# A factorised-interaction tower on eight cores: the first chunk's layouts made by TensorE, three split slots for four, and layer 2 in one fp32 product

### What is the reference?

```python
e = stack([tbl_0[ids[:, 0]], ..., tbl_31[ids[:, 31]]], axis=1)
h = x = e
for i, (W, b) in enumerate(((W0, b0), (W1, b1), (W2, b2))):   # O = 128, 128, 1
    z = einsum('bhd,bmd,ohm->bod', h, x, W.reshape(O, H, F))
    z = relu(z + b[None, :, None])
    if i < 2:
        h, direct = z[:, :O // 2, :], z[:, O // 2:, :]
    else:
        direct = z
    directs.append(direct)
z = sum(concatenate(directs, axis=1), axis=-1)                # 129 features
h = concatenate([z, dense_ctx], axis=1)
h = maximum(h @ W_top1 + b_top1, 0)
h = maximum(h @ W_top2 + b_top2, 0)
y = h @ W_top3
```

### What does the change do?

The first chunk no longer waits for its layouts from DRAM. TensorE makes six blocks of them (`xrep`, the four early rotations and the first late one) from the gathered rows, by 24 fp32 products of 128 columns with 0/1 matrices (`pick`, a new load of 512 KB), and ScalarE and VectorE copy them out of PSUM; the late rotations still come by DMA. Only chunk 0's layer 0 slots come before the first step; chunk 1's move into the first step, which has 12 slots. Chunk 0's h is spread by two fp32 products into PSUM, where VectorE reads it. In every chunk one slot (half 1, u 0) goes from split to whole: three split slots for four. Layer 2 takes `h1` in fp32, and the activation, the subtraction and the weights' parts for its high and low parts are gone. `XQ` and `XQrot` are loaded chunk by chunk in place of four chunks at once, and the across products, the read-outs of z0 and z1 and the dense network's parts stand at other places in the steps.

```diff
-W1_SPLIT = W1_TILES // 2
+W1_SPLIT = W1_TILES // 2 + 2
 
 AHEAD = 2
-
-STREAM = [("L1", 0, 0), ("L1", 0, 1), ("L1", 1, 0), ("L1", 1, 1), ("L0", 0, 0), ("L1", 2, 0), ("L1", 2, 1), ("L0", 1, 0),
-          ("L1", 3, 0), ("L1", 3, 1)]
+PICKS = 2 + ROT // 2
+
+LAYER1 = [("L1", u, half, 0) for u in range(ROT_PAIRS) for half in range(2)]
+STREAM = LAYER1[0:4] + [("L0", 0, 0, 2)] + LAYER1[4:6] + [("L0", 1, 0, 2)] + LAYER1[6:8]
+FIRST_STREAM = (LAYER1[0:4] + [("L0", 0, 0, 1), ("L0", 1, 0, 1)] + LAYER1[4:6] + [("L0", 0, 0, 2)] + LAYER1[6:8]
+                + [("L0", 1, 0, 2)])
 
 
 def forms_of(entry):
-    kind, u, half = entry
-    return "split" if kind == "L1" and half == 1 else "whole"
+    kind, u, half, _ = entry
+    return "split" if kind == "L1" and half == 1 and u >= 1 else "whole"
...
-AT_Z1, AT_Z0 = 3, 9
-AT_H1LO, AT_DIRECT = 5, 6
-AT_V = 6
-
-Z2_PRODUCT, Z2_SUM, Z2_OUT = (1, 0), (1, 0), (1, 4)
+AT_Z0, AT_Z1 = 3, 6
+AT_DIRECT = 7
+AT_V = 7
+AT_X_MAIN = {**{(q, 9): q + AHEAD for q in range(1, NQ - AHEAD)}, (0, 6): 1, (0, 11): 2}
+AT_FIRST_Z0 = 7
+
+Z2_PRODUCT, Z2_SUM, Z2_OUT = (1, 3), (1, 5), (1, 6)
...
-XQ_AT = {1: 0, 5: 2, 9: 3}
-XQ_LATE = {1: 1}
+XQ_AT = {1: [0, 1, 2, 3, 4, 5], 2: [6, 7], 4: [8], 5: [9], 6: [10, 11], 7: [12], 8: [13], 9: [14], 10: [15]}
...
-        self.q = step + AHEAD if self.kind == "L0" else step
+        self.q = step + ahead
 
 
 def all_slots():
-    layer0, layer1 = ([k for k in STREAM if k[0] == kind] for kind in ("L0", "L1"))
-    slots = [Slot((e, forms_of(e)), step, i) for step in range(-AHEAD, 0) for i, e in enumerate(layer0)]
+    slots = [Slot(e, -1, u) for u, e in enumerate([("L0", 0, 0, 1), ("L0", 1, 0, 1)])]
     for q in range(NQ):
-        stream = STREAM if q + AHEAD < NQ else layer1
-        slots += [Slot((e, forms_of(e)), q, at) for at, e in enumerate(stream)]
+        stream = FIRST_STREAM if q == 0 else STREAM if q + AHEAD < NQ else LAYER1
...
-PX_AT = {(0, 5): 2, (1, 5): 3, **{(QUAD * k - AHEAD, 2): QUAD - 1 + k for k in range(1, NK)}}
+PX_AT = {(0, 5): 1, (0, 10): 2, (1, 6): 3, **{(QUAD * k - AHEAD, 8): QUAD - 1 + k for k in range(1, NK)}}
...
+        pick = P[:, P_RING - 1, :, :].rearrange("p t n -> p (t n)").rearrange("p (k n) -> p k n", n=128)
+
+        first_banks, last_banks = ps("first_banks", [128, 4, T]), ps("last_banks", [128, 4, T])
+        pz1, pV = first_banks[:, 0:2, :], first_banks[:, 2:4, :]
+        pz0, pM = last_banks[:, 0:2, :], last_banks[:, 2:4, :]
+
+        def picked(k):
+            banks, k = (first_banks, k) if k < QUAD else (last_banks, k - QUAD)
+            return banks[:, :, GATHERS * D * k:GATHERS * D * k + GATHERS * D]
+
+        def by_blocks(a):
+            return a.rearrange("p (n c) -> p n c", n=REP)
...
-            def load_xq(k):
-
+            def load_xq(q):
+
+                k, c = divmod(q, QUAD)
+                rows = slice(F * c, F * c + F)
                 if k >= XQ_RING:
                     sp.wait_ge(q_done, k - XQ_RING + 1)
-                for c in range(QUAD):
-                    sp.wait_ge(*written(QUAD * k + c))
-                sp.dma_start(XQ[:, k % XQ_RING, :], quad_rows(xs, k, 0)).then_inc(xq_loaded[k % XQ_RING], 16)
+                sp.wait_ge(*written(q))
+                sp.dma_start(XQ[rows, k % XQ_RING, :], xs[q, 0:F, :]).then_inc(xq_loaded[k % XQ_RING], 16)
                 if k >= 1:
                     if k >= 2:
                         sp.wait_ge(px_made, QUAD + k - 1)
-                    sp.dma_start(XQrot[:, :], quad_rows(xs, k, F // 2)).then_inc(xqrot_loaded, 16)
+                    sp.dma_start(XQrot[rows, :], xs[q, F // 2:F // 2 + F, :]).then_inc(xqrot_loaded, 16)
...
+            sp.dma_start(P[:, P_RING - 1, :, :].rearrange("p t n -> p (t n)"), pick_d).then_inc(pick_loaded, 16)
+            write_scratch(sp, 0, range(REP))
             load_late(0)
+            write_scratch(sp, 1, range(REP))
+            load_xrep(1)
+            load_early(1)
+            load_across(1)
             write_scratch(sp, 2, range(REP))
             load_late(1)
             load_xrep(2)
             load_early(2)
+            load_across(2)
             load_late(2)
...
+                if q == XG_RING and g == 0:
+                    pool.wait_ge(pick_done, PICKS)
...
+                if x.kind == "L1" and x.q == 0:
+                    dve.wait_ge(h_spread, x.half + 1)
+                    other = pV[:, x.half, :]
+                elif x.kind == "L1":
+                    dve.wait_ge(h_loaded[x.q % 2], 2 * turn_past_first(x.q, 2))
                     other = hrep[:, x.q % 2, x.half, :]
                 else:
-                    dve.wait_ge(xrep_loaded[x.q % XREP_RING], turn(x.q, XREP_RING))
+                    if x.q == 0:
+                        dve.wait_ge(copied_a, 1)
+                    else:
+                        dve.wait_ge(xrep_loaded[x.q % XREP_RING], turn_past_first(x.q, XREP_RING))
                     other = xrep[:, x.q % XREP_RING, :]
...
-            def h1_low(q):
-                dve.wait_ge(h1_ready, q + 1)
-                nc.vector.tensor_tensor(h1[H:128, :], h1f, h1[0:H, :].bitcast(F32),
-                                        ALU.subtract).then_inc(h1lo_ready, 1)
...
-            for step in range(-AHEAD, 0):
-                for x in STEPS[step]:
-                    product(x)
-                px_product(step + AHEAD)
-                px_low(step + AHEAD)
+            for k in range(QUAD, PICKS):
+                dve.wait_ge(pick_done, PICKS)
+                nc.vector.tensor_copy(by_blocks(xrot[:, 0, k - 1, :]), picked(k)).then_inc(copied_v, 1)
+            for x in STEPS[-1]:
+                product(x)
+            px_product(0)
+            px_low(0)
...
-                if q + 1 < NQ:
-                    nc.scalar.activation(h1[0:H, :], z[0:H, :], ACT.Relu, bias=b1t[0:H, :])
...
-            for q in range(AHEAD):
-                write_scratch(act, q, range(REP // 2, REP))
+            for k in range(QUAD):
+                act.wait_ge(pick_done, QUAD)
+                to = xrep[:, 0, :] if k == 0 else xrot[:, 0, k - 1, :]
+                nc.scalar.copy(by_blocks(to), picked(k)).then_inc(copied_a, 1)
             act.wait_ge(w1f_loaded, 16)
             nc.scalar.copy(W1hi[:, :, :], W1f[:, W1_SPLIT:W1_TILES, :]).then_inc(w_hi, 1)
-            act.wait_ge(w2_loaded, 16)
-            nc.scalar.copy(W2hi[:, :, :], w2).then_inc(w_hi, 1)
+            px_high(0)
...
-                if q + 1 == NQ:
-
+                if q == 0:
                     pe.wait_ge(w2f_loaded, 16)
-                    pe.wait_ge(h1_ready, NQ)
-                    nc.tensor.matmul(pV[:, k % 2, :], W2f[:, :], h1f, start=False, stop=True).then_inc(v_done, 1)
-                    return
-                pe.wait_ge(h1lo_ready, q + 1)
+                pe.wait_ge(h1_ready, q + 1)
                 if c == 0 and k >= 2:
                     pe.wait_ge(z2_ready, REP * (k - 1))
-                nc.tensor.matmul(pV[:, k % 2, :], W2lo[:, c, :], h1[:, :], start=c == 0, stop=False)
-                nc.tensor.matmul(pV[:, k % 2, :], W2hi[:, c, :], h1[:, :], start=False,
-                                 stop=c == QUAD - 1).then_inc(v_done, 1)
+                nc.tensor.matmul(pV[:, k % 2, :], W2f[:, c, :], h1f, start=c == 0, stop=c == QUAD - 1).then_inc(v_done, 1)
...
+            pe.wait_ge(pick_loaded, 16)
+            pe.wait_ge(*gathered(0))
+            for k in range(PICKS):
+                for n in range(REP):
+                    rows = slice(F * n, F * n + F)
+                    last = nc.tensor.matmul(picked(k)[:, n, :], pick[rows, k, :], XG[rows, 0, :], start=True, stop=True)
+                last.then_inc(pick_done, 1)
+            pe.wait_ge(copied_v, 2)
+            for x in STEPS[-1]:
+                main(x)
+            pe.wait_ge(w_lo, 1)
+            x_main(0)
+            pe.wait_ge(h_made, 1)
+            for half in range(2):
+                nc.tensor.matmul(pV[:, half, :], pick[0:H, PICKS + half, :], hT, start=True, stop=True).then_inc(h_spread, 1)
...
+    pick = np.zeros((128, PICKS + 2, 128), np.float32)
+    for k in range(PICKS):
+        of = np.arange(128) // REP if k == 0 else m[:, k - 1]
+        for n in range(REP):
+            pick[F * n + of, k, np.arange(128)] = 1
+    for half in range(2):
+        pick[F * half + np.arange(128) // REP, PICKS + half, np.arange(128)] = 1
+    w2 = np.zeros((H, W2_TILES, 128), W2.dtype)
     for c in range(QUAD):
-        w2[:, c, F * c:F * c + F] = np.concatenate([W2, W2])
+        w2[:, c, F * c:F * c + F] = W2
```

More of the change, by code:

```diff
@@ L77, in gather_after @@
     return 2 + 7 * n // 8 if q < 2 * QUAD else 20 + 2 * (n - QUAD * GATHERS)
-TO_HID1, TO_HID2, TO_Y = [(13, 6), (13, 8), (14, 1), (14, 2)], (15, 3), (15, 5)
-HID1_OUT, HID2_OUT, Y_OUT = {(13, 9): (0, 1), (14, 7): (2, 3)}, (15, 6), (15, 7)
+TO_HID1, TO_HID2, TO_Y = [(13, 9), (14, 1), (14, 2), (14, 3)], (15, 3), (15, 5)
+HID1_OUT, HID2_OUT, Y_OUT = {(14, 3): (0, 1), (14, 7): (2, 3)}, (15, 6), (15, 7)
```

(127 more changed lines are left out.)

39 lines of the change are left out of this document (11 added, 28 removed).

### What does the profiler show before the change?

The page is one execution under the profiler, slowest core; times in us unless marked ns, Lnnn a source line. Parts: engine busy times, 40 slices in busy tenths (PEclk is TensorE's granted clock), DMA queues, the critical chain, the costliest instruction groups (busy, mean ns, idle before and its releaser), DMA issues.

```text
span 373.9 us, 3065 instructions; the slowest of 8 cores (365.1 to 373.9 us)
## 1 busy us (share of the span) xinstructions
PE 320.2 (86%) x962; PEld 177.6 (48%) x962; DVE 293.0 (78%) x284; ACT 134.7 (36%) x181; POOL 100.3 (27%) x68
## 2 busy tenths in 40 slices
PE   2906729998179999999999999999999999999980
PEld 1402315554045555565455556554646564667550
DVE  2002649997099999999999999999999999699210
ACT  1010222443043443536161626262535262535220
POOL 2726218854034454695353000000000000000000
PEclk9976679999769999999999999999999999999965
DMA  6489566675643755669474725780837310300000
GB/s 183 113 213 299 167 222 187 176 142 108 189 154 105 257 146 215 200 151 261 129 200 188 229 103 188 220 273 14 288 120 205 122 48 0 59 1 0 0 0 0
DMA packets 23120, 54.92 MB, mean 147 GB/s; under 512 B 5150, under 2 KB 10928, under 8 KB 19136
## 3 DMA queue, kind: packets, MB, share of 16 engines
q1 hardware_dynamic: 15184, 42.76, 36.5%
q10 hardware_dynamic: 5872, 10.92, 10.5%
q0 software_dynamic: 2048, 1.05, 2.4%
HBM read 44.23 MB, written 2.10 MB: 124 GB/s over the span
## 4 chain that ended last, share of the span: by engine, by line
PE 37%; DVE 20%; DMA 15%; issue 13%; POOL 5%; ACT 4%; SPq 2%; ACTq 1%; DVEq 0%; POOLq 0%
PE pz L700 18%; DVE P L426 11%; DMA XQrot<-x_scratch 6%; DVE Plo L436 5%; POOL XG L393 5%; PE pz L695 4%; PE pz L691 3%; PE pz L692 3%; DMA hrep<-hT_rows 3%; DMA XG<-in_table,ids_t 2%; DMA w0x<-in_w0x 2%; DMA x_scratch<-XG 2%; DVE h L464 1%; SPq L269 1%; PE pz L709 1%
## 5 line engine op out<-in xcount | busy, mean ns | idle before, releaser
L426 DVE TENSOR_TENSOR P<-xrot,hrep 128x1024 f32<-128x1024 f32 x128 | 152.5, 1219 | 6.6 <-DMA hrep<-hT_rows 6.1
L700 PE MATMUL pz<-P,W1f 128*128 128x512 f32 x256 | 124.9, 611 | 7.4 <-DVE P L426 7.4
L393 POOL DMA_INDIRECT XG<-in_table,ids_t x64 | 100.1, 1565 | 103.1 <-DVE P L426 88.3
L555 ACT CAST Phi<-P 128x1024 fp32r<-128x1024 f32 x64 | 66.8, 1047 | 125.3 <-DVE P L426 118.0
L436 DVE TENSOR_TENSOR Plo<-P,Phi 128x1024 fp32r<-128x1024 f32 x64 | 78.0, 1219 | 4.8 <-ACT Phi L555 4.8
L691 PE MATMUL pz<-Phi,W1lo 128*128 128x512 f32 x128 | 74.5, 582 | 0.0
L700 PEld LDWEIGHTS pz<-P,W1f 128*128 128x128 f32 x256 | 48.3, 193 | 54.1 <-issue 47.8
L700 PE MATMUL pz<-P,W0f 128*128 128x512 f32 x128 | 64.9, 635 | 9.2 <-DVE P L426 9.2
L695 PE MATMUL pz<-Plo,W1hi 128*128 128x512 f32 x128 | 42.0, 410 | 14.9 <-DVE Plo L436 14.7
L426 DVE TENSOR_TENSOR P<-xrot,xrep 128x1024 f32<-128x1024 f32 x32 | 38.8, 1218 | 16.8 <-DMA xrot<-x_scratch 16.8
L692 PE MATMUL pz<-Phi,W1hi 128*128 128x512 f32 x128 | 50.6, 396 | 0.0
(11 more groups left out here) (63 smaller groups left out, 144.9 us busy)
## 6 DMA issues: line engine op xcount, KB each, us to landing
xrot<-x_scratch SPq DMA_DIRECT2D x30, 1024.0 KB, 8.2
hrep<-hT_rows ACTq DMA_DIRECT2D x32, 256.0 KB
xrep<-x_scratch SPq DMA_DIRECT2D x16, 256.0 KB
x_scratch<-XG SPq DMA_DIRECT2D x60, 32.0 KB
xrot<-x_scratch SPq DMA_DIRECT2D x2, 768.0 KB
W1f<-in_w ACTq DMA_DIRECT2D x1, 1024.0 KB
XG<-in_table,ids_t POOLq DMA_INDIRECT x64
XQ<-x_scratch SPq DMA_DIRECT2D x4, 256.0 KB
```

Of the source, the lines that this page charges most:

```text
L393: nc.gpsimd.indirect_dma_start(XG[:, q % XG_RING, D * g:D * g + D], None, table, bass.IndirectOffsetOnAxis(ap=idx[:, n:n + 1], axis=0)).th ...
L426: nc.vector.tensor_tensor(P[:, ring % P_RING, :, :], pair, other.unsqueeze(1).broadcast_to([128, 2, T]), ALU.mult).then_inc(made, 1)
L555: nc.scalar.copy(Phi[:, (x.part - 1) % PART_RING, :, :], whole).then_inc(hi_ready, 1)
L700: last = nc.tensor.matmul(acc, full_w[:, t, :], P[:, (x.n - 1) % P_RING, t, :], start=opens and t == 0, stop=closes and t == 1)
```

### How fast was the old version?

| what | value |
|---|---|
| time, median of 3 runs | 376.96 us (376.5 to 377.53) |
| the profiled execution's own time | 375.77 us |
| its span, slowest core | 373.9 us (cores: 365.1 to 373.9) |
| TensorE matmul busy | 320.2 us, 86% |
| VectorE busy | 293.0 us, 78% |
| ScalarE busy | 134.7 us, 36% |
| GpSimd busy | 100.3 us, 27% |
| mean granted TensorE clock, slowest core | 0.933 |

### What was predicted before the run?

Bound by a chain of transfers until layer 1 at 52.28 us, then by VectorE and TensorE, both nearly full. Terms: -17 +3.4 -2 +1 -9 = -24, giving 353 us, range 346 to 362.

### Faster or slower?

The kernel now needs 3.2% less time.

| | before | after |
|---|---|---|
| time, median | 376.73 us (374.67 to 377.53, 4 runs) | 365.72 us (362.91 to 370.26, 4 runs) |
| span of the profiled execution, slowest core | 373.9 us | 361.1 us |
| TensorE matmul busy | 320.2 us | 334.2 us |
| VectorE busy | 293.0 us | 264.9 us |
| ScalarE busy | 134.7 us | 110.7 us |

The ratio is 0.968, 95% interval 0.960 to 0.976: faster by 11 us, where 24 were forecast.

The account below looks back on a forecast made before the run.

Parts of the forecast that it names:

- The steady steps: Steps after the lead-in: from 18.06 us each to 17.9, 2 us saved over thirteen.
- The 18.06: Length of a steady step in the kernel before, taken from six steps, 315.97 - 207.60.
- The 1.3 us of gaps: TensorE's gaps in each steady step, beside 16.8 us of slots and passes; VectorE's relief lets TensorE keep perhaps 0.4.
- Layer 2 in fp32: In each steady step, layer 2 in fp32 costs TensorE 0.4 us more.
- The last two steps and the tail: End of the kernel: the last two steps, TensorE-bound, lose 1 us.
- The start: Lead-in before layer 1: first product near 23 us, layer 1 near 35, 17 us earlier.
- its two terms: Lead-in: small products and copies 8 to 9 us; then some 12 us more from first product to layer 1.
- Chunk 1's slots in step 0: Two layer 0 slots, now inside step 0, take back 3.4 us, at 1.72 each.
- the wait for XQrot: Wait of 10.8 us before the across product, which comes six slots later: 2 us kept, 9 saved.
- The split slot made whole: In each steady step, one slot made whole costs TensorE 0.33 us.

### Why was the prediction wrong: TensorE had no room in the steps, and layer 2 in fp32 loaded it?

The forecast was 353 us, the measured time 365.72: the gain was 11 us of 24.

**The main cause.** Two things happened. The new start and the new order of loads won about 21 us by step 3. Then every step became 0.7 us longer, 18.52 for 17.80, because layer 2 in fp32 takes 0.78 us more of TensorE than its two fp32r passes did, in steps in which TensorE has next to nothing to spare. With layer 2 alone put back to high and low parts, at its old place in the step, the kernel took 357.42 us for 365.72, with steps of 17.74. With only the two steady parts of the change (three split slots, layer 2 in fp32) in the kernel before, it got slower, 384.18 us for 376.92. With the start kept and both parts undone it took 360.12.

**The steady steps: this is the step that failed.** It held that steps of 18.06 us would fall to 17.9, since TensorE had 1.3 us of gaps in each and VectorE's relief would give some back. They rose to 18.52. Three things were wrong in it.

- The 18.06 was an average over six steps, the last of which lasted 19.8 because a part of the dense network (1.3 us) and the sums of layer 2 (0.8) stand in it. The five ahead of it were 17.7.
- The 1.3 us of gaps came from adding up passes at 1.72, 1.38 and 0.23 us, which makes 16.8. Two steps of each four took 17.37 and 17.38, and in them TensorE had no gap to speak of. Some 0.4 of the 0.6 between is what a change of height costs around the across product of 32 rows: its two passes take 0.65 us for the usual 0.47, and each slot beside them 0.1 more. No relief of VectorE gives that back. In 80 us of steady work TensorE was idle for 1.9 us, under half a microsecond a step.
- Layer 2 in fp32 was priced at 0.4 us more. It cost 0.78. The other half is its 64 rows: padded with zeros to 128 rows, with the same passes, the steps fell from 18.30 to 17.90 and the time to 360.00 us.

Together the steps from the third to the thirteenth were forecast to gain, and lost 5.8 us, or 7.1 if the part of the dense network that moved behind them is put back. The last two steps and the tail were forecast to lose 1 us and lost 2.6, of which that part is 1.3.

**The start: the time was right, its two terms were not.** First products were forecast at 23 us and layer 1 near 35; they came at 25.64 and 34.84, against 27.23 and 52.28 before. The products with 0/1 matrices and their copies took less than the 8 to 9 us forecast, 6.6, but could begin only at 19.02, behind TensorE's warm-up products, 4 us after the rows were at hand. From the first product to layer 1 it took 9.2 us, 2.8 less than forecast. That the two misses cancel is luck.

**Chunk 1's slots in step 0, and the wait for XQrot: two misses that nearly cancel.** The two slots moved into the first step were priced at 3.4 us, their passes. The step became 8.8 us longer. The h of chunk 1 is now made inside it and spread by DMA; VectorE waited 3.17 us for it on the slowest core, TensorE 4.28 us for VectorE, and then ran at half clock until 64 us. Filling TensorE's wait with other products gave no gain (368.19 us): up to step 3 two cores at full clock won 0.3 and 2.7 us, and two others at a clock of 0.81 lost 1.3 and 2.0. So the price of the wait is not settled more closely. Against that, the wait for XQrot was forecast to save 9 of its 10.8 us. VectorE no longer sat idle ahead of that product at all, and from the start of step 1 to step 3 the kernel was 12.5 us shorter, as the half clock behind the wait and a wait of 1.9 us in step 1 went too. With the kernel before's start and loads kept (the two steady parts alone) that wait was still there, 12.4 us. So at step 3 21.2 us of the 22.6 forecast had been won, for reasons that differ from the forecast's.

The split slot made whole was priced at 0.33 us a step. That is what its passes take, but it came out at nothing: with four split slots put back into the changed kernel the steps were 18.54 for 18.52, since TensorE then waited for VectorE's low parts (the time was 368.84 for 365.72, a difference that lies ahead of step 3). Between the two kernels with layer 2 in two parts it is the same (17.74 with three split slots, 17.78 with four). Trading VectorE's 1.2 us for TensorE's 0.33 was an even exchange. Layer 2 traded 0.7 us of VectorE and of ScalarE for 0.78 of TensorE, and that was a loss.

The Trainium skill, "TensorE: Matmul & The Clock Gate", section "Step-by-step: what each phase is for", says that a weight load is pulled ahead of running matmuls where row groups don't conflict or where it goes to the background buffer, and that a weight load's time doesn't depend on the number of rows. The trace agrees on the load's time: 0.18 us for 64 rows, 0.19 for 128. It shows the load pulled ahead by 0.43 us between products of equal height, and not at all where the height changes. Padding 64 rows to 128 saved 0.40 us a step, although twice as many rows were loaded and multiplied.

### What carries over to other kernels?

When two engines are both near full, look at a single step in which one of them ran without a gap, and take its length as the floor; a sum of pass times is not one. Work moved off the other engine is then worth at most the mean step less that floor (0.4 us of 17.8 here, and half of that is the sums of layer 2, which only one step in four holds), while whatever it costs the binding engine is paid in full. Compare the height of a product with its neighbours': 64 rows among 128 cost as much again as the additional passes of fp32. And check each term of a forecast by itself: the start and the first steps came out near the forecast here because misses of some 3 to 5 us had opposite signs.

### What did the runs show of the hardware?

- A pair of changes between products of 128 and 64 rows cost TensorE 0.40 us in a step of 18.30, seen as 1.81 for 1.72 in the slot ahead, 1.05 for 0.85 in the product itself, and 0.1 in the slot behind. The weight load, 0.43 us ahead of its product at equal heights, began with the product at a change of height.
- Within 4.28 us without work TensorE's granted clock fell to half (1.2 GHz) and stayed there until 64 us, a mean of 0.60 from 56 to 64. With the idle time filled by other products it did not fall on those cores.
- In that run with the filled wait the clock was also seen at 0.81, between its two levels, with TensorE never idle: on two cores of one die for about 15 us, while the other two of that die stood at 1.00, and on two cores of the other die for 6 us. Whole slots took 2.10 us for 1.72 there. The Trainium skill, "TensorE: Matmul & The Clock Gate", section "Seeing it yourself", describes a peak-current limit that holds a die at 13/16 of its clock (0.81) once three of its cores run dense matmuls, for as long as the load lasts. The level agrees; in this trace it took two cores of four and did not last, and the clock was 1.00 from 70 us to 338 with all eight cores in their steady steps.
- A last store issued at 353.3 us in one trace ended the span at 366.3, 13 us later, where the same store took 7 us in another (354.0 to 361.1).
